# Decay exponents of a gated delta rule summed by TensorE, and the second half's keys prepared between the rows of the first half's substitution

**Profiler page.** One profiled execution on the slowest core, in us unless ns is written; L12 is line 12 of the kernel. 1 busy time (PEld: TensorE's weight loads), 2 busy tenths in 40 slices (PEclk: granted clock), 3 DMA queues, 4 the chain that ended last, 5 costly groups with the idle time before them and its releaser, 6 DMA issues.

```text
span 592.0 us, 15589 instructions
## 1 busy us (share of the span) xinstructions
PE 428.5 (72%) x6520; PEld 248.3 (42%) x6520; DVE 422.1 (71%) x855; ACT 292.9 (49%) x682; POOL 141.7 (24%) x253
## 2 busy tenths in 40 slices
PE   3768788889999988998526980771895476567855
PEld 2433343322333223343316870351564465555644
DVE  6787587788888988864141336457897889489697
ACT  2707566687788787876202332464344243233142
POOL 4012333222212211230751442404500350000020
PEclk9957899999999999996756995696897875675968
DMA  3567370352244210000104962000000002000002
GB/s 102 159 139 127 116 109 5 106 84 57 83 103 112 76 16 7 2 17 0 42 35 129 267 181 79 0 3 0 3 2 2 3 4 42 17 3 3 1 1 72
DMA packets 51227, 34.16 MB, mean 58 GB/s; under 512 B 13910, under 2 KB 48470, under 8 KB 51030
## 3 DMA queue, kind: packets, MB, share of 16 engines
q1 hardware_dynamic: 50134, 30.94, 21.3%
q0 software_dynamic: 1024, 2.23, 1.1%
HBM read 20.18 MB, written 11.80 MB: 54 GB/s over the span
## 4 chain that ended last, share of the span: by engine, by line
PE 41%; DVE 31%; ACT 12%; issue 6%; DMA 6%; POOL 2%; SPq 1%; ACTq 0%; DVEq 0%; POOLq 0%
PE ps L716 10%; DVE mx L908 6%; PE ps L697 6%; PE ps L659 4%; ACT PR L814 4%; DVE Mp L1890 4%; DVE mt L1888 4%; DMA KS<-Dk 3%; PE ps L1150 3%; PE ps L1175 2%; PE ps L1574 2%; PE ps L1611 2%; DVE bst L255 2%; ACT OT L828 1%; PE ps L1522 1%
## 5 line engine op out<-in xcount | busy, mean ns | idle before, releaser
L908 DVE TENSOR_REDUCE mx<-ps 128x2 f32<-128x1024 f32 (+3 forms) x160 | 172.1, 1114 | 40.7 <-PE ps L665 29.6
L814 ACT ACTIVATE PR<-ps 128x512 f32<-128x512 f32 (+3 forms) x384 | 166.3, 491 | 60.2 <-PE ps L697 57.0
L716 PE MATMUL ps<-PR,VX 128*9 128x256 f32 (+4 forms) x1408 | 98.4, 353 | 8.3 <-ACT OT L828 4.5
L659 PE MATMUL ps<-KS,QS 48*128 48x512 bf16 (+3 forms) x384 | 65.0, 346 | 15.8 <-DVE mx L908 7.7
L697 PE MATMUL ps<-QS,KS 51*128 51x512 bf16 (+3 forms) x384 | 66.7, 344 | 9.8 <-ACT PR L814 7.5
L559 POOL TENSOR_SCALAR_AFFINE_SELECT PR<-PR 128x512 f32<-128x512 f32 x64 | 40.7, 636 | 108.1 <-ACT PR L814 108.1
L697 PEld LDWEIGHTS ps<-QS,KS 51*128 51x128 bf16 x384 | 18.8, 93 | 73.4 <-ACT PR L814 58.9
L716 PEld LDWEIGHTS ps<-PR,VX 128*9 128x9 f32 x1408 | 21.2, 88 | 44.3 <-issue 16.0
L283 PE MATMUL ps<-ident,XN 128*128 128x128 f32 x48 | 11.7, 396 | 33.4 <-ACT XN L1308 17.9
L665 PE MATMUL ps<-maskW,eyeW 64*128 64x128 bf16 (+1 forms) x512 | 33.1, 220 | 0.0
L665 PEld LDWEIGHTS ps<-maskW,eyeW 64*128 64x128 bf16 x512 | 26.2, 104 | 13.3 <-issue 2.9
(11 more groups left out here) (267 smaller groups left out, 790.5 us busy)
## 6 DMA issues: line engine op xcount, KB each, us to landing
W1s<-in_L_ffn_W_dram SPq DMA_DIRECT2D x16, 256.0 KB, 3.4
W2s<-in_L_ffn_W_dram SPq DMA_DIRECT2D x16, 256.0 KB, 4.3
QS<-Dq SPq DMA_DIRECT2D x6, 384.0 KB, 6.1
KS<-Dk SPq DMA_DIRECT2D x6, 384.0 KB, 9.7
Dq<-QP SPq DMA_DIRECT2D x4, 384.0 KB, 2.6
Dk<-KP SPq DMA_DIRECT2D x4, 384.0 KB, 3.3
BT<-places SPq DMA_DIRECT2D x4, 288.0 KB, 4.0
X<-in_L_attn_x_dram SPq DMA_DIRECT2D x4, 256.0 KB, 3.8
```

The costliest lines, as they stand in the source:

```text
L659: mm = nc.tensor.matmul(o[:, j, z * w:z * w + w], QS[rows, 2 * b + c, g, a, qi * P:qi * P + P], KS[rows, 2 * b + k0 // QH, g, a, 0:w], sta ...
L716: mm = nc.tensor.matmul(bank(PVB)[32 * e:32 * e + HD + 1, 512 - w + lo:512 - w + lo + n_q], VX[:, b * BPB + kb, 4 * g + e, :], PR[:, tile_ ...
L814: nc.scalar.activation(PR[:, k % SLOTS, e, 0:w], sbank(r)[:, 0:w], ACT.Exp).then_inc(a_sr, 1)
L908: nc.vector.tensor_reduce(o, x, AX.X, ALU.max, negate=True).then_inc(a_vr, 1)
```

**Old kernel.**

- time, median of 3 runs: 590.84 us (590.7 to 592.6)
- the profiled execution: 593.86 us, span 592.0 us
- granted TensorE clock, mean: 0.841 of full speed
- busy share of the span: PE 72%, VectorE (DVE) 71%, ScalarE (ACT) 49%, POOL 24%
- chain that ended last, by engine: PE 41%, DVE 31%, ACT 12%, issue 6%, DMA 6%, POOL 2%
- chain, substitution lines L1890 and L1888: 4% and 4% of the span

**Task.**

```python
x = x + attention(layernorm(x)); x = x + mixture_of_16_experts(layernorm(x))
...
xs = silu(conv_x(x @ W_in[:, :128])); zs = silu(conv_z(x @ W_in[:, 128:]))
q, k, v = l2norm(xs @ W_q), l2norm(xs @ W_k), xs @ W_v
gk = -exp(A_log) * softplus(xs @ W_gk + dt_bias)      # decay log, per head and token
beta = sigmoid(xs @ W_b + b_b)
def step(S, inp):
    qt, kt, vt, bt, gt = inp
    S = S * exp(gt)
    u = bt * (vt - kt @ S)
    S = S + outer(kt, u)
    return S, qt @ S
_, o = scan(step, 0, (q, k, v, beta, gk))
o = o * rsqrt(mean(o * o) + EPS) * g_norm_w * silu(xs @ W_g)
x = x + concat(o @ W_so, zs) @ W_out
x = x + receptance_mixing(layernorm(x))
```

**Patch.** The decay logs are kept positive (a rate), and beta enters as `lost` = -log beta through the same sums, so that neither the multiplied keys `KB` nor their transpose are formed. `decay_sums` builds the whole 32x32 exponent table of every chunk in PSUM by eight products of 512 columns and five of 32 columns for a half, from `ident`, `ntri`, `blk` and a table `rates` that POOL writes; ScalarE takes `Exp` from PSUM, and the four VectorE instructions that made the table go. The gram products of a half come behind its `decay_sums` on TensorE. `normed_keys` is split: `key_norms(1)` runs before row 13 of the first half's substitution, `normed_keys(1)` before row 20, and `take_steps(0)` before row 14 of the second half's. The squares of the second half and a copy of the first half's step matrices go to ScalarE. The gate convolution is split, one part before the first `decay_sums` and three behind the second half's projections; the second half's gram products move ahead of the first half's `solve_products`.

```diff
+        NORMS_AT, KEYS_AT, STEPS_AT = 13, 20, 14
...
+        Ed = [XC[:, i, 0:S].rearrange("p (n s) -> p n s", s=32) for i in range(2)]
...
-        KB = Mp[:, :, :]
...
+        rates = AG[:, :, 32:64]
...
             for hf in range(2):
                 if hf:
+                    pool.wait_ge(c_ed, 1)
+                pool.wait_ge(c_gk, hf + 1)
+                nc.gpsimd.tensor_tensor(rates, upto[:, :].unsqueeze(1).to_broadcast([P, NH, 32]),
+                                        rowwise(sm[:, hf, 2, :], 32), ALU.mult).then_inc(c_gu, 1)
+                if hf:
                     pool.wait_ge(c_tt, 1)
-                pool.wait_ge(c_kn, hf + 1)
-                nc.gpsimd.tensor_tensor(KB, KN[:, :, :], rowwise(sm[:, hf, 8, :], 32), ALU.mult).then_inc(c_kb, 1)
+                c.fence(nc.gpsimd.memset(Mp[:, :, :], 0.0))
+                nc.gpsimd.memset(Mp[:, :, :].rearrange("p t s -> p (t s)")[:, 0:32 * 32:33], 1.0).then_inc(c_mi, 1)
                 pool.wait_ge(c_pje, NG * (hf + 1))
                 if hf:
                     pool.wait_ge(c_w, NR)
                 nc.gpsimd.tensor_copy(R[:, :, 0:DV], PJ[:, :, 2 * DK:2 * DK + DV]).then_inc(c_r, 1)
-                pool.wait_ge(c_kbt, hf + 1)
-                c.fence(nc.gpsimd.memset(Mp[:, :, :], 0.0))
-                nc.gpsimd.memset(Mp[:, :, :].rearrange("p t s -> p (t s)")[:, 0:32 * 32:33], 1.0).then_inc(c_mi, 1)
-                pool.wait_ge(c_kq, hf + 1)
-                pool.wait_ge(c_n, hf + 1)
+                pool.wait_ge(c_kq, 2 * hf + 2)
+                pool.wait_ge(c_n, 2 * hf + 2)
                 pool.wait_ge(c_ge, hf + 1)
...
             project_chunks(pe, 0)
-            gate_sums(pe, 0)
+            gate_conv(pe, 0, 1)
+            decay_sums(pe, 0)
             gram_products(pe, 0)
-            gate_conv(pe)
             project_chunks(pe, 1)
+            gate_conv(pe, 1, 4)
+            decay_sums(pe, 1)
+            gram_products(pe, 1)
             solve_products(pe, 0)
             step_products(pe, 0)
-            gate_sums(pe, 1)
-            gram_products(pe, 1)
             state_steps(pe, 0)
...
-        def gate_sums(pe, hf):
+        def decay_sums(pe, hf):
+            pe.wait_ge(c_cst, 2 + GH)
+            pe.wait_ge(c_pje, NG * (hf + 1))
+            half = NH // 2
+            for x in range(2):
+                nc.tensor.matmul(bank(x), ident[:, :], dmask[:, :].unsqueeze(1).to_broadcast([P, half, 32]),
+                                 start=True, stop=False)
             pe.wait_ge(c_gk, hf + 1)
-            pe.wait_ge(c_cst, 2)
-            nc.tensor.matmul(bank(6)[:, 0:NH], tri[:, :], sm[:, hf, 2, :], start=True, stop=True)
-            nc.tensor.matmul(bank(6)[:, NH:2 * NH], blk[:, :], sm[:, hf, 2, :], start=True, stop=True).then_inc(c_gc, 1)
+            if hf:
+                pe.wait_ge(c_ge, 1)
+            rate, lost = sm[:, hf, 2, :], sm[:, hf, 15, :]
+            o = bank(6)
+            nc.tensor.matmul(o[:, 0:NH], tri[:, :], rate, start=True, stop=True)
+            nc.tensor.matmul(o[:, 2 * NH:3 * NH], blk[:, :], rate, start=True, stop=True)
+            nc.tensor.matmul(o[:, NH:2 * NH], blk[:, :], rate, start=True, stop=False)
+            nc.tensor.matmul(o[:, NH:2 * NH], ntri[:, :], rate, start=False, stop=False)
+            nc.tensor.matmul(o[:, NH:2 * NH], ident[:, :], lost, start=False, stop=True).then_inc(c_gc, 1)
+            for x in range(2):
+                n = slice(half * x, half * x + half)
+                for lhs, y in ((ntri, rate), (ident, lost)):
+                    nc.tensor.matmul(bank(x), lhs[:, :], y[:, n].unsqueeze(2).to_broadcast([P, half, 32]),
+                                     start=False, stop=False)
+            pe.wait_ge(c_gu, hf + 1)
+            for x in range(2):
+                mm = nc.tensor.matmul(bank(x), blk[:, :], rates[:, half * x:half * x + half, :], start=False, stop=True)
+            mm.then_inc(c_ep, 1)
         def gram_products(pe, hf):
-            pe.wait_ge(c_kq, hf + 1)
-            pe.wait_ge(c_n, hf + 1)
-            pe.wait_ge(c_kbt, hf + 1)
-            if hf:
-                pe.wait_ge(c_age, 4)
             for n in range(NH):
+                if n % 16 == 0:
+                    pe.wait_ge(c_n, 2 * hf + n // 16 + 1)
+                    pe.wait_ge(c_kq, 2 * hf + n // 16 + 1)
+                if hf and n % 8 == 0:
+                    pe.wait_ge(c_at, n // 8 + 1)
                 for h in range(GH):
                     mm = nc.tensor.matmul(bank(2 + n // 8)[band(h), n % 8 * 64:(n % 8 + 1) * 64],
-                                          KT2[band(h), n, :], KQ[band(h), n, :], start=True, stop=True)
...
+                                          KQ[band(h), n, 0:32], KQ[band(h), n, :], start=True, stop=True)
...
             decays(act, 0)
-            for q in range(4):
-                act.wait_ge(c_zp, q + 1)
-                nc.scalar.activation(ZS[:, 512 * q:512 * q + 512], bank(7), ACT.Silu,
-                                     bias=cb[:, 1:2]).then_inc(c_zs, 1)
+            gates_out(act, 0, 1)
             copy_projections(act, 1, 0, NG)
-            copy_solutions(act, 0, 0, 3)
+            square_keys(act)
             decay_logs(act, ca, 1)
-            copy_solutions(act, 0, 3, NR)
             inverse_norms(act, ca, 1)
+            gates_out(act, 1, 4)
             decays(act, 1)
+            copy_solutions(act, 0, 0, NR)
+            for g in range(4):
+                copy_steps(act, g)
             for k in range(HC):
...
+        def square_keys(act):
+            act.wait_ge(c_pje, 2 * NG)
+            act.wait_ge(c_at, 4)
+            nc.scalar.activation(squares[1], PJ[:, :, 0:2 * DK], ACT.Square).then_inc(c_sq, 1)
+        def copy_steps(act, g):
+            act.wait_ge(c_age, g + 1)
+            x = quarter(AG[:, :, :], g)
+            nc.scalar.activation(x[:, :, :, 64:96], x[:, :, :, 0:32], ACT.Copy).then_inc(c_agc, 1)
...
-            act.wait_ge(c_gs, hf + 1)
-            nc.scalar.activation(sm[:, hf, 5:8, :], gsum[:, :, :], ACT.Exp).then_inc(c_ge, 1)
-            act.wait_ge(c_dd, hf + 1)
-            nc.scalar.activation(Ed[:, :, :], Ed[:, :, :], ACT.Exp).then_inc(c_ed, 1)
+            act.wait_ge(c_gc, hf + 1)
+            nc.scalar.activation(sm[:, hf, 5:8, :], bank(6)[:, 0:3 * NH].rearrange("p (a n) -> p a n", a=3), ACT.Exp,
+                                 scale=-1.0).then_inc(c_ge, 1)
+            act.wait_ge(c_ep, hf + 1)
+            nc.scalar.activation(Ed[hf].rearrange("p n s -> p (n s)"), ps[:, 0:2, :].rearrange("p b x -> p (b x)"),
+                                 ACT.Exp, scale=-1.0).then_inc(c_ed, 1)
             g0 = 2 * DK + DV
             nc.scalar.activation(GT[hf], PJ[:, :, g0:g0 + DV], ACT.Silu).then_inc(c_gg, 1)
...
+            key_norms(dve, v, 0)
             normed_keys(dve, v, 0)
             systems(dve, v, 0)
-            normed_keys(dve, v, 1)
-            take_steps(dve, 0)
+            invert(dve, v, 0)
             systems(dve, v, 1)
+            invert(dve, v, 1)
+            turn_queries(dve, 1)
             take_steps(dve, 1)
...
+                    dve.wait_ge(c_sq, 1)
+                else:
+                    v.fence(nc.vector.tensor_tensor(sq[:, n, :], PJ[:, n, 0:2 * DK], PJ[:, n, 0:2 * DK], ALU.mult))
+                i = nc.vector.tensor_reduce(ss[:, n, :], squares[hf][:, n, :].rearrange("p n (a k) -> p n a k", k=DK),
...
+        def normed_keys(dve, v, hf):
+            w = sm[:, hf, 14:16, :]
             dve.wait_ge(c_ga, hf + 1)
-            v.fence(nc.vector.tensor_scalar(s(14), s(0), 0.0, None, ALU.max))
-            v.fence(nc.vector.tensor_tensor(s(14), s(14), s(4), ALU.add))
-            nc.vector.tensor_scalar(s(2), s(14), sm[:, hf, 13, 0:1], -1.0, ALU.mult, ALU.mult).then_inc(c_gk, 1)
-            v.fence(nc.vector.tensor_scalar(s(15), s(10), 1.0, None, ALU.add))
-            v.fence(nc.vector.reciprocal(s(8), s(15)))
+            v.fence(nc.vector.tensor_scalar(w, sm[:, hf, 0:2, :], 0.0, None, ALU.max))
+            v.fence(nc.vector.tensor_tensor(w, w, sm[:, hf, 3:5, :], ALU.add))
+            nc.vector.tensor_scalar(sm[:, hf, 2, :], sm[:, hf, 14, :], sm[:, hf, 13, 0:1], None, ALU.mult
+                                    ).then_inc(c_gk, 1)
             dve.wait_ge(c_rs, hf + 1)
             if hf == 0:
                 dve.wait_ge(c_clr, 3)
             else:
                 dve.wait_ge(c_kd, 2)
                 dve.wait_ge(c_r, 2)
-                dve.wait_ge(c_qg, 1)
-            newton(v, rs, ss, sm[:, hf, 14:16, :].rearrange("p a n -> p (a n)").rearrange("p (n a) -> p n a", a=2))
+            newton(v, rs, ss, sm[:, hf, 8:10, :].rearrange("p a n -> p (a n)").rearrange("p (n a) -> p n a", a=2))
             nc.vector.tensor_tensor(KN[:, :, 0:DK], PJ[:, :, DK:2 * DK], rowwise(rs[:, :, 1], DK), ALU.mult
                                     ).then_inc(c_kn, 1)
...
+            for n in (slice(0, NH // 2), slice(NH // 2, NH)):
```

(121 more changed lines are left out.)

9 lines of the change are left out of this document (removed).

**Outcome.** Change in run time: -0.87%.

The changed kernel took 586.27 us (median of 20 runs, 583.02 to 592.08); in the same series the kernel before took 592.15 us (588.56 to 595.58). The ratio is 0.9913, 95% interval 0.9891 to 0.9936: faster by 0.9%, about 5.2 us, and not by the 16.4 us forecast. The ratio compares the means of the fast executions, so it differs a little from the ratio of the medians, which are 5.9 us apart; one of the 20 executions, the 592.08 us, was in the slow state and is left out of it. The profiled execution took 583.87 us.

The account below looks back on a forecast made before the run. VectorE was taken to bound the kernel where the change acts; the second half's solve products, at 508.9, would start 16.4 us earlier: 590.8 - 16.4 = 574.4, say 575 us, between 569 and 583.

Parts of the forecast that it names:

- The start of the second substitution: Between the halves: TensorE ends the gram products at about 461, the second substitution starts near 464, 19.5 us earlier.
- the 3.5 us of the first half: First half: exponent sums to 412, gram products to 418, then multiply and transpose; substitution starts about 421 instead of 424.33.
- The strongest way to the other side: Wide and gram products at lower clock, twice as long; VectorE stands at rows 13, 20; 594 us; slower: chance 0.04.
- The length of the second substitution: Second half on VectorE: from start near 464, with take_steps (2.6 us) between its rows, to ready near 492.
- VectorE would be ready near 492: End of the second substitution: VectorE ready near 492, with take_steps (2.6 us) between its rows.
- TensorE's queue and VectorE meeting: Before second-half solve products: TensorE, through solve/step products (to about 472), take_steps (474), 17.5 us state steps, reaches 492.5, meeting VectorE.
- What follows it stays: After the second half's solve products start (508.89 before): the rest stays, so the change is worth only their earlier start.

**Why the kernel became faster, and by less than forecast.**

**The main cause of the measured outcome.** The change lets VectorE start the second substitution 19.8 us earlier, counted from VectorE's first addition to a projected gate (the common start below), and 7.4 us of that are lost again in that same substitution, where POOL's preparation of the second half now falls. The row instructions there read two SBUF tensors, and while a POOL instruction runs, such an instruction is stopped: five took 1.5 us instead of 0.4 us, and one took 2.0 us. Before, the same POOL products ran while VectorE made the exponents. When POOL prepared only one of the second half's 32 chunks, the five stops went away and the kernel took 578.2 us instead of 586.6 us on the same chip (5.9 us by the ratios to the kernel before, 8.4 us by the medians). With all the work kept but brought forward, mostly under VectorE's transposes and PSUM products, two of the five stops were left, the second substitution was 3.5 us shorter and the kernel took 582.6 us (2.8 us less by the ratios). The sixth stop, 1.6 us, was in every trace of the changed kernel and its variants; no run removed it.

**The start of the second substitution: right.** The forecast was 3.5 us at the first substitution and 19.5 us at the second; the traces show 3.7 us (24.4 to 20.7) and 19.8 us (83.6 to 63.8). TensorE was through with the second half's gram products 61 us after the common start, as forecast (461 on the forecast's scale, on which the common start is 399.96). When the keys were put behind the rows again, with everything else kept, the kernel took 602.5 us against 594.2 us of the kernel before it, with VectorE standing 14.02 us for TensorE. How much of the 19.8 us the sums on TensorE bring by themselves, no run tells.

In the 3.5 us of the first half there is some luck. They were worked out from TensorE's sums alone. These ended at 407.61 us, 6.6 us behind the rate, and TensorE then waited 1.22 us for VectorE's keys, which the same stops by POOL had held up: 1.09 us instead of 0.23 us for one instruction of 64 columns and 2.10 us instead of 0.96 us for the key product. So the gram products started 12.6 us behind the common start and not 12.0, and still ended at 18.0 as forecast, because they took 5.3 us (408.83 to 414.15) and not the 6.05 us of before.

**The strongest way to the other side: it did not happen.** It put the wide products and the gram products at the lower clock and had VectorE stand at rows 13 and 20. The granted clock was 1.00 in both stretches (399.0 to 407.6 and 444.0 to 457.2 us), two wide products took 1.88 us, and VectorE waited 0.25 us at row 13 and not at all at row 20.

**The length of the second substitution: the step that failed.** The forecast took the old rows' 23.4 us, 2.6 us of `take_steps` and 1.9 us of transpose, about 28 us, "VectorE would be ready near 492". From the first row to the transpose's end it took 35.1 us (459.94 to 495.03), 7.2 us more: `take_steps` and the transpose were 2.5 and 1.9 us, and the stops in the rows cost 7.4 us. The row durations were taken from a stretch of the kernel before in which POOL was idle, and what would run on POOL beside them was not asked. The trace of the kernel before had such stops, where VectorE made the exponents (last section).

**TensorE's queue and VectorE meeting: right, for a different reason.** The forecast put both near 492, which is 92.5 us behind the common start. They met, at 99.0 and 98.8 us (state steps end at 495.20, inverse ready at 495.03), but since one cause delayed both: `take_steps(0)` came 16.1 us behind the start of the substitution instead of 10.3 us as with short POOL products, and the state steps after it. With the short POOL products they met at 93.2 and 93.0 us, close to the forecast; there TensorE reached the state steps 75.4 us behind the common start and not 72, its solve and step products having taken 15 us and not 11. The state steps were put at 17.5 us, for which the forecast shows no row; in the changed kernel they took 17.9 us. When only TensorE's chain was freed, by holding POOL back until after `take_steps`, TensorE waited 4.01 us and the kernel took 586.5 us, no better than 586.6 us.

**"What follows it stays": wrong in one trace by 3 us.** From the second half's solve products to the end it was 83.1 us before and 86.2 us after. Windows of the kernel before and of the changed one, in the step products of the second half (columns: window, its length, busy us and count of TensorE, its weight loads, VectorE, ScalarE, POOL, then the granted clock, DMA share and GB/s):

```profile
515.00:517.00 2.00, 1.63 (x107) 1.46 (x98) 0.00 (x0) 0.76 (x2) 0.00 (x0) 1.00 0.00 0
```

```profile
506.00:508.00 2.00, 1.67 (x65) 1.67 (x68) 0.56 (x1) 0.00 (x0) 0.00 (x0) 0.56 0.04 8
508.00:510.00 2.00, 1.88 (x75) 1.74 (x67) 1.31 (x4) 0.00 (x0) 0.00 (x0) 0.58 0.00 0
```

In the kernel before, at the full clock (2.4 GHz), 128 of the step products took 1.99 us. In the changed one, whose granted clock was 0.56 and 0.58, so mostly the lower level of 1.2 GHz, they took 3.55 us. A second trace of the same kernel ran them in 1.99 us and had 84.0 us from the solve products on; variants with the same tail had 83.4 to 85.1 us. So the tail differs from execution to execution by 1 to 3 us, of which the longer step products explain 1.6 us in the first trace; no run here ties it to the change.

**The sum.** 16.4 us were forecast. In the profiled pair 9.3 us were won from the common start to the solve products and 3.1 us given back behind them, 6.2 us; the second trace of the changed kernel won 7.7 us and gave back 0.9 us, 6.8 us; 20 runs of each say 5.2 us. Without five of the six stops the solve products started 15.2 us earlier than before, close to the forecast.

**What to carry to other kernels.**

When work is moved under a chain of small VectorE instructions, list what POOL will run in the same stretch. Each of its SBUF-reading instructions can cost that chain nearly its own length (here 1.16 us for one of 1.6 us), and the loss does not show as waiting: compare an instruction's length with that of the same shape elsewhere. Try to put POOL's work under VectorE's transposes and PSUM products, which kept their lengths here. Where two chains meet at a point, expect nothing from shortening one.

**What the runs showed of the hardware.**

A VectorE `tensor_tensor` with both operands in SBUF that starts while a POOL product or copy runs is stopped until that one is nearly done. How long after POOL it ends depends on its own length: 0.05 us for 0.20 us (417.69 against 417.64), 0.24 us for 0.38 us (466.57 against 466.33), 0.29 us for 0.42 us (480.93 against 480.64), 0.81 us for 0.96 us (406.35 against 405.54). So it ends about its own length less 0.14 us behind POOL. POOL's products took 1.60 us beside the rows, against 1.49 us beside instructions of VectorE that were not stopped.

In the kernel before, both engines were stopped in turn. VectorE, then POOL:

```profile
413.92 2.23 DVE L1868 TENSOR_TENSOR XC<-XC,mt 128x1024 f32<-128x1024 f32 x1
416.18 2.39 DVE L1869 TENSOR_TENSOR XC<-XC,dmask 128x1024 f32<-128x1024 f32 x1
```

```profile
413.58 1.48 POOL L1466 TENSOR_TENSOR XT<-XT,sm 128x768 f32<-128x768 f32 x1
415.02 2.46 POOL L1468 TENSOR_TENSOR R<-XT,sm 128x768 f32<-128x768 f32 x1
```

By an estimate from two lengths of the same trace, 0.43 us for 256 columns and 0.96 us for 768, 1024 columns take VectorE 1.2 us when it is not stopped. The exponent subtraction of 413.92 waited for POOL's queries (end at 415.06) and ended at 416.15. POOL's key product, issued at 415.02, waited for it and took 2.46 us instead of 1.48 us. VectorE's next instruction waited for that product (end at 417.48) and ended at 418.57.

Not stopped were VectorE's transposes and its products with one operand in PSUM: with POOL busy from 461.72 to 464.65 in the variant with its products brought forward, they took 1.96 us and 0.41 us, as without it.

The Trainium skill, "SBUF — State Buffer", section "Who interferes with whom", states that a VectorE instruction with two SBUF inputs contends with a GpSimd (here POOL) instruction that reads SBUF, and that the one issued second blocks until the first ends. The traces agree: 1.52 to 1.56 us where 0.4 us is the instruction's own length, and in the kernel before the order of issue decided each of the three waits. The same section exempts a GpSimd instruction that only writes; here a two-operand VectorE product took its plain 0.23 us (from 403.13) while POOL's memset ran from 402.96 to 403.91. A `tensor_scalar` with one SBUF operand, started under the same memset at 403.39, was held: 0.56 us instead of 0.19 us, to 403.95.
